# Fetching the last gather of each head step row by row through the Sync engine

## The edit

In the fourth tile of each head step GpSimd issues 15 gathers in place of 16. The rows of the sixteenth are fetched by the Sync engine: TensorE brings its 128 row numbers onto one partition (`last_ps`), VectorE copies them to `rows_last`, and the Sync engine loads them into registers 16 at a time and issues one DMA of one row (1 KB) for each, into one of three buffers. TensorE mixes these rows in with one matmul behind the first dense passes of that slot, and only this matmul signals `combined` for the fourth tile. The row numbers and the spread weights have one copy in place of three, so VectorE waits for `combined` of the tiles whose numbers it overwrites. The loads of the dense table move from the Sync engine to ScalarE's queue, and the adjacency of the next batch is loaded in four quarters.

```diff
--- before.py
+++ after.py
@@ -138,12 +138,15 @@
     gap = sb("gap", [P, T, TOPK])
     wexp = sb("wexp", [P, T, TOPK])
     wsum = sb("wsum", [P, T])
-    rows = [sb(f"rows{i}", [P, T * GATHERS], U32) for i in range(3)]
-    spread = [sb(f"spread{i}", [P, T, GATHERS, BAND]) for i in range(3)]
+    rows = sb("rows", [P, T * GATHERS], U32)
+    spread = sb("spread", [P, T, GATHERS, BAND])
     chosen = sb("chosen", [P, 2, 2, TOPK])
     lifted = sb("lifted", [P, 2, 2, TOKENS, TOPK])
     qT = [sb(f"qT{i}", [P, N]) for i in range(3)]
 
+
+    got_last = [sb(f"got_last{i}", [P, 2 * D]) for i in range(3)]
+    rows_last = [sb(f"rows_last{i}", [1, P], U32) for i in range(3)]
     got = [sb(f"got{i}", [P, GATHERS, 2 * D]) for i in range(2)]
     kv = sb("kv", [P, T, 2 * D])
     keyT = sb("keyT", [P, N])
@@ -193,6 +196,7 @@
     keyT_ps = probT_ps[:, 0:P]
     proj_ps = probT_ps[:, 0:D]
     headT_ps = score_ps[:, 0:P]
+    last_ps = score_ps[0:1, 384:384 + P]
     moved_ps = score_ps[:, 256:256 + 4 * GATHERS].rearrange("p (q g) -> p q g", q=4)
     sum_ps = comb_ps[:, 256:512].rearrange("p (i k) -> p i k", i=2)
 
@@ -218,6 +222,8 @@
     gathered = [sem(f"gathered{t}") for t in range(T)]
 
     gathered_end = [sem(f"gathered_end{i}") for i in range(PER_BAND)]
+    fetched = [sem(f"fetched{i}") for i in range(3)]
+    last_ready = sem("last_ready")
     combined, kv_copied = sem("combined"), sem("kv_copied")
     keyT_ready, keyT_copied = sem("keyT_ready"), sem("keyT_copied")
     scored, neg_ready, prob_ready = sem("scored"), sem("neg_ready"), sem("prob_ready")
@@ -260,7 +266,11 @@
             sp.dma_start(x_in[:, :, :], x[b].rearrange("(t p) d -> p t d", p=P)).then_inc(x_loaded, 16)
 
         def load_adj(b):
-            sp.dma_start(adj_i[:, :, :], adj[b].rearrange("(t p) j -> p t j", p=P)).then_inc(adj_loaded, 16)
+            sp.dma_start(adj_i[:, :, :], adj[b].rearrange("(t p) j -> p t j", p=P)).then_inc(adj_loaded, T * 16)
+
+        def load_tile(b, t):
+
+            sp.dma_start(adj_i[:, t, :], adj[b][t * P:(t + 1) * P, :]).then_inc(adj_loaded, 16)
 
         def store(b):
             sp.wait_ge(fin_ready, (b + 1) * T)
@@ -268,12 +278,20 @@
             sp.wait_ge(out_stored, (b + 1) * 16)
             sp.sem_inc(fin_free, 1)
 
-        def load_chunk(b, c, first=False):
-
-            if not (first and c < 2):
-                sp.wait_ge(dense_done, b * PASSES + (c - 1) * CHUNK)
-            k = (c % (CHUNKS // 2)) * KEYS
-            sp.dma_start(tab[c % 2][:, :, :], dense[:, k:k + KEYS, :]).then_inc(tab_loaded[c % 2], 16)
+        def fetch(s, h, reuse=True):
+            sp.wait_ge(last_ready, s + 1)
+            sp.sem_inc(held, 1)
+            if reuse:
+                sp.wait_ge(combined, s * T - T)
+                sp.sem_inc(held, 1)
+            for p0 in range(0, P, 16):
+                _, row = nc.values_load_multi_w_load_instructions(
+                    rows_last[buf(h)][0:1, p0:p0 + 16], engines=[mybir.EngineType.SP], min_val=0,
+                    max_val=GH * ROWS - 1,
+                    skip_runtime_bounds_check_because="a row number is a key of each side and a head")
+                for i in range(16):
+                    sp.dma_start(got_last[buf(h)][p0 + i:p0 + i + 1, :],
+                                 table[bass.ds(row[i], 1), :]).then_inc(fetched[buf(h)], 16)
 
         def first():
             load_x(0)
@@ -289,15 +307,17 @@
             sp.wait_ge(fold_copied, SIDES * H // 4)
 
         def batch(b, first=False, last=False):
-            if not last:
-                sp.wait_ge(x_used, b + 1)
-                load_x(b + 1)
-                sp.wait_ge(adj_cast, b + 1)
-                load_adj(b + 1)
-            for c in range(CHUNKS):
-                if c == 5 and not first:
+            for h in range(GH):
+                fetch(b * GH + h, h, reuse=not (first and h < 2))
+                if h == 0 and not last:
+                    sp.wait_ge(x_used, b + 1)
+                    load_x(b + 1)
+                    sp.wait_ge(adj_cast, b + 1)
+                if h < 2 and not last:
+                    load_tile(b + 1, 2 * h)
+                    load_tile(b + 1, 2 * h + 1)
+                if h == 2 and not first:
                     store(b - 1)
-                load_chunk(b, c, first)
             if last:
                 store(b)
 
@@ -329,11 +349,11 @@
                     pool.wait_ge(combined, slot - 1)
                     pool.sem_inc(held, 1)
                 for c in range(PER_BAND):
-                    for g in range(c, GATHERS, PER_BAND):
+                    for g in range(c, GATHERS - 1 if t == T - 1 else GATHERS, PER_BAND):
                         pool.indirect_dma_start(
                             out=got[t % 2][:, g, :], out_offset=None, in_=table,
                             in_offset=bass.IndirectOffsetOnAxis(
-                                ap=rows[buf(h)][:, t * GATHERS + g:t * GATHERS + g + 1], axis=0),
+                                ap=rows[:, t * GATHERS + g:t * GATHERS + g + 1], axis=0),
                         ).then_inc(gathered_end[c] if last and n == SLOTS - 1 else gathered[t], 16)
 
         schedule(pool, first, batch)
@@ -435,6 +455,10 @@
                 for u in range(nt):
                     mm = pe.matmul(moved_ps[:, 2 * q + u, :], lifted[:, u, q, :, :].rearrange("p e r -> p (e r)"),
                                    group_of[:, :], start=True, stop=True)
+            if t0 + nt == T:
+
+                mm = pe.matmul(last_ps, group_of[:, GATHERS - 1:GATHERS],
+                               lifted[:, nt - 1, 0, :, :].rearrange("p e r -> p (e r)"), start=True, stop=True)
             mm.then_inc(moved_ready, nt)
 
         def turn(b, k):
@@ -556,7 +580,8 @@
 
                 end = last and n == SLOTS - 1
                 if not end:
-                    pe.wait_ge(gathered[t], s * (GATHERS * 16) + GATHERS * 16)
+                    own = (GATHERS - 1 if t == T - 1 else GATHERS) * 16
+                    pe.wait_ge(gathered[t], s * own + own)
                 pe.wait_ge(spread_ready, s * T + (T if t >= 2 else 2))
                 pe.wait_ge(kv_copied, slot)
 
@@ -564,15 +589,23 @@
                 pe.wait_ge(sum_taken, b * 8 + sums)
                 for c in range(PER_BAND):
                     if end:
-                        pe.wait_ge(gathered_end[c], BANDS * 16)
+                        pe.wait_ge(gathered_end[c], (BANDS - c // (PER_BAND - 1)) * 16)
                     for j in range(BANDS):
                         g = j * PER_BAND + c
-                        mm = pe.matmul(comb_ps[j * BAND:(j + 1) * BAND, 0:2 * D], spread[buf(h)][:, t, g, :],
+                        if t == T - 1 and g == GATHERS - 1:
+                            continue
+                        mm = pe.matmul(comb_ps[j * BAND:(j + 1) * BAND, 0:2 * D], spread[:, t, g, :],
                                        got[t % 2][:, g, :], start=(c == 0), stop=(c == PER_BAND - 1))
-                mm.then_inc(combined, 1)
+                if t < T - 1:
+                    mm.then_inc(combined, 1)
 
                 a = attend_no(b, n, 0, first, last)
                 k = passes(b, k, w[0], first)
+                if t == T - 1:
+                    pe.wait_ge(fetched[buf(h)], P * 16)
+                    pe.sem_clear(fetched[buf(h)])
+                    pe.matmul(comb_ps[P - BAND:P, 0:2 * D], spread[:, t, GATHERS - 1, :], got_last[buf(h)][:, :],
+                              start=False, stop=True).then_inc(combined, 1)
                 if n == 11 and not last:
                     pe.wait_ge(q_copied, b * GH + 4)
                     transpose_xn(b * 2 + 2)
@@ -644,7 +677,7 @@
             copy(xnT, front_ps[0][:, :]).then_inc(xnT_copied, 1)
 
         def gnn_adj(b):
-            act.wait_ge(adj_loaded, b * 16 + 16)
+            act.wait_ge(adj_loaded, b * (T * 16) + T * 16)
             copy(adj_f[:, :, :], adj_i[:, :, :]).then_inc(adj_cast, 1)
 
         def gnn_hu(b):
@@ -703,6 +736,11 @@
             act.wait_ge(dense_done, past(m - 1))
             copy(wideT[k % 2][:, :], wideT_ps[:, :]).then_inc(wideT_copied, 1)
 
+        def load_chunk(c):
+
+            k = (c % (CHUNKS // 2)) * KEYS
+            act.dma_start(tab[c % 2][:, :, :], dense[:, k:k + KEYS, :]).then_inc(tab_loaded[c % 2], 16)
+
         def take_dense(b, half):
             act.wait_ge(dense_done, b * PASSES + (half + 1) * HALF_PASSES)
             act.wait_ge(z_ready, b * 2 + (half + 1))
@@ -721,6 +759,8 @@
                     take_wideT(b, k - 1)
                 elif not first:
                     take_wideT(b - 1, PASSES - 1)
+                if k >= 2 and (k - 2) % CHUNK == 0 and not (first and k == 2) and not (last and k == PASSES - 2):
+                    load_chunk((k - 2) // CHUNK + 1)
                 if k + 2 < PASSES:
                     raise_(b, k + 2)
                 elif not last:
@@ -750,6 +790,9 @@
             gnn_adj(0)
             gnn_hu(0)
```

(12 more changed lines are left out.)

## The program it belongs to

```python
x = x + gnn(layernorm(x), adj)                       # L0_gnn_ref
y = layernorm(x)
sim = einsum('pbnhd,pkhd->pbnhk', q_pk(y), pk_keys)   # two sides, 128 keys each
scores, idx = top_k(sim, 16)                         # per side
final_scores, pk_idx = top_k(all 16 x 16 sums, 16)
w, ind = softmax(final_scores), index[pk_idx] + h * 128 * 128
k = einsum('bnhk,bnhkd->bnhd', w, keys_table[ind])    # 16 rows per token and head
v = einsum('bnhk,bnhkd->bnhd', w, values_table[ind])
attn = softmax(where(causal, q @ k.T, -max))
out = concat_heads(attn @ v) @ Wo
x = x + out
```

## Baseline

| | value |
|---|---|
| median of 3 runs | 9585.9 us (9584.96 to 9593.11) |
| profiled execution | 9582.64 us, span 9580.8 us |
| busy share | PE 84%, PEld 65%, DVE 75%, ACT 51%, POOL 71% |
| chain that ended last | PE 52%, DVE 36%, issue 6%, ACT 5%, POOL 1% |
| granted TensorE clock, mean | 0.889 of full speed |
| DMA packets | 445985, 1516.88 MB |
| gathers | 7168 (16 in each of 448 slots) |

### One profiled run, no edit

The page is one execution under the profiler, slowest core; times in us unless marked ns, Lnnn a source line. Parts: engine busy times, 40 slices in busy tenths (PEclk is TensorE's granted clock), DMA queues, the critical chain, the costliest instruction groups (busy, mean ns, idle before and its releaser), DMA issues.

```text
span 9580.8 us, 181202 instructions
## 1 busy us (share of the span) xinstructions
PE 8071.9 (84%) x51232; PEld 6244.7 (65%) x51232; DVE 7214.6 (75%) x32005; ACT 4861.2 (51%) x14163; POOL 6791.3 (71%) x7177
## 2 busy tenths in 40 slices
PE   5888888888888888889888898888888888888888
PEld 4666666666666666667666676666666666666676
DVE  7787777777777777777777777777777777777775
ACT  3555445554454554545545454454554545545454
POOL 5776767767677776777767677677776767767666
PEclk7899889898898988989888898898998889988898
DMA  4554445544455544555545455455554545545454
GB/s 122 165 170 156 155 154 165 165 159 156 155 162 162 161 158 156 162 159 166 159 150 161 157 168 159 155 161 160 166 166 149 161 154 166 169 149 162 147 168 138
DMA packets 445985, 1516.88 MB, mean 158 GB/s; under 512 B 123760, under 2 KB 141552, under 8 KB 379248
## 3 DMA queue, kind: packets, MB, share of 16 engines
q0 software_dynamic: 344064, 939.98, 32.4%
q1 hardware_dynamic: 100848, 564.37, 17.0%
HBM read 1499.66 MB, written 4.19 MB: 157 GB/s over the span
## 4 chain that ended last, share of the span: by engine, by line
PE 52%; DVE 36%; issue 6%; ACT 5%; POOL 1%; DVEq 1%; DMA 0%; ACTq 0%; SPq 0%; POOLq 0%
PE dense_ps L460 20%; DVE wide L1104 10%; PE comb_ps L570 10%; PE wideT_ps L446 5%; DVE onehot L995 4%; PE front_ps L400 4%; PE score_ps L436 4%; DVE chosen L1000 3%; DVE hits L1068 3%; DVE onehot L988 3%; PE score_ps L497 2%; PE score_ps L485 2%; ACT expo L696 2%; DVE neg L1121 2%; PE probT_ps L503 2%
## 5 line engine op out<-in xcount | busy, mean ns | idle before, releaser
L333 POOL DMA_INDIRECT got<-in_table,rows x7168 | 6789.4, 947 | 2770.8 <-issue 2137.8
L460 PE MATMUL dense_ps<-tab,wideT 128*128 128x256 f32 x16384 | 3963.4, 385 | 4.7 <-ACT kv_d L631 3.8
L460 PEld LDWEIGHTS dense_ps<-tab,wideT 128*128 128x128 f32 x16384 | 3010.5, 193 | 636.2 <-issue 274.9
L1104 DVE SCALAR_TENSOR_TENSOR wide<-const_ps,rank,expo 128x128 f32<-128x128 f32 x8192 | 2303.1, 344 | 1260.1 <-PE wideT_ps L446 981.4
L696 ACT ACTIVATE expo<-sim_d,shift 128x128 f32<-128x128 f32 x8192 | 2596.6, 393 | 117.8 <-DVE wide L1104 117.2
L631 ACT ACTIVATE wideT<-wideT_ps 128x512 f32<-128x512 f32 x2048 | 1211.3, 591 | 1076.8 <-PE wideT_ps L446 1071.2
L446 PE MATMUL wideT_ps<-ident,wide 128*128 128x128 f32 x8192 | 1237.7, 274 | 117.7 <-DVE wide L1104 60.5
L446 PEld LDWEIGHTS wideT_ps<-ident,wide 128*128 128x128 f32 x8192 | 1005.9, 141 | 384.4 <-DVE wide L1104 101.4
L570 PE MATMUL comb_ps<-got,spread 128*32 128x256 f32 x14336 | 1071.5, 450 | 7.9 <-DMA got<-in_table,rows 4.1
L436 PE MATMUL score_ps<-group_of,lifted 128*128 128x16 f32 x1792 | 345.2, 330 | 550.9 <-DVE lifted L1011 550.9
L570 PEld LDWEIGHTS comb_ps<-got,spread 128*32 128x32 f32 x14336 | 479.3, 125 | 486.2 <-issue 288.5
(11 more groups left out here) (155 smaller groups left out, 8399.6 us busy)
## 6 DMA issues: line engine op xcount, KB each, us to landing
tab<-in_dense SPq DMA_DIRECT2D x512, 1024.0 KB
got<-in_table,rows POOLq DMA_INDIRECT x7168, 2.7
adj_i<-in_adj SPq DMA_DIRECT2D x16, 1024.0 KB, 8.8
x_in<-in_x SPq DMA_DIRECT2D x16, 256.0 KB
out<-fin SPq DMA_DIRECT2D x16, 256.0 KB, 6.2
tab<-in_wqpk_t SPq DMA_DIRECT2D x1, 512.0 KB, 10.7
tab<-in_keys_t SPq DMA_DIRECT2D x1, 512.0 KB, 15.8
wq_sb<-in_wq SPq DMA_DIRECT2D x1, 512.0 KB, 13.5
```

The lines of the kernel that those rows point to most:

```text
L333: pool.indirect_dma_start(out=got[t % 2][:, g, :], out_offset=None, in_=table, in_offset=bass.IndirectOffsetOnAxis(ap=rows[buf(h)][:, t * ...
L460: mm = pe.matmul(dense_ps[:, v * 2 * D:(v + 1) * 2 * D], wideT[k % 2][:, (2 * u + v) * P:(2 * u + v + 1) * P], tab[(k // CHUNK) % 2][:, (2 ...
L1104: last = dve.scalar_tensor_tensor(wide[k % 2][:, 2 * u + v, :], count_ps[:, v, :], rank1[:, 2 * half + v, key:key + 1], expo[k % 2][:, 2 * ...
```

## Measured

Change in run time: +3.6%.

The changed kernel takes 9935.1 us (median of 8 runs, 9929.07 to 9942.87) where the kernel before took 9586.9 us beside it: a ratio of 1.0364, with a 95% interval of 1.0353 to 1.0375. It is slower by 348 us, 3.1 us for each of the 112 head steps. The prediction said 9850 us and a range of 9600 to 10500.

A forecast was written before the change was run, and what follows sets the result against it. The prediction took a lockstep of TensorE and VectorE to bound the kernel. It summed 9586 - 10 (gather less) + 110 (added chain work) + 165 (late Sync engine) to about 9850 us, range 9600 to 10500.

The forecast's parts named there:

- One gather less on GpSimd buys almost nothing: GpSimd's gathers: one less in each of 112 steps frees 140 us of GpSimd and buys at most about 10 us.
- The rival: GpSimd paces the steps, the Sync engine is in time, 140 us come back: 9450 us; chance of faster 0.13.
- The work added to the chain: New work on TensorE, VectorE and ScalarE: 0.5 to 1.5 us a step, 55 to 170 us in all.
- the right suspect: Fourth tile: last combining matmul behind a dense pass, ScalarE's copy of kv no longer hidden: some 0.8 us.
- the other suspects: Turning row numbers into one partition on TensorE, about 0.33 us, and their copy on VectorE, about 0.2 us.
- The Sync engine is late by 1 to 2 us a step: Row fetch on the Sync engine: late in the shorter steps, 1 to 2 us a step on average, 110 to 220 us.
- the time that the fetch may take: From numbers to the fourth tile's request: three tiles of 21.4 us, one combination and one pass, about 70 us.

## Looking back

### Why the prediction was right, and where its sizes were off

The main cause of the loss is that the rows fetched by the Sync engine arrive after TensorE asks for them, in six of the seven head steps of a batch. The row numbers of a head step exist only at the end of the step before. From there eight loads and 128 DMAs of one row take 64.0 to 64.4 us up to the last issue, and the matmul that reads the rows (the late matmul) starts 66.1 to 67.4 us after the numbers in head steps 2 to 7. With only 64 rows to fetch it starts after 60.0 us in the third head step and after 64.0 to 66.0 us in the other five; in the first it starts after 80.3 us. The next row numbers are made behind the late matmul, so a late start delays them, and with them the next fetch. With no row fetched by the Sync engine and all else of the change in place the kernel took 9651 us, with 64 rows 9652 us, with 112 rows 9661 us, and with all 128 rows 9935 us. So the rows of the Sync engine cost 284 of the 348 us, and 16 rows (8 us) less would have cost nothing. Making the fetch 3.3 us longer, by loading the numbers 8 at a time, made the kernel 358 us slower again, in a single run.

Point by point:

- *One gather less on GpSimd buys almost nothing.* Right. Leaving out that gather alone gave a ratio of 0.9996 (0.9987 to 1.0006). GpSimd's gathers with their issue fill 93% of the span (about 8930 of 9581 us), but TensorE waits only 8 us for them, and GpSimd's waits for TensorE grew from 582 to 778 us. The rival, that GpSimd paces the steps and 140 us come back, was wrong: a busy share is not a place on the chain.
- *The work added to the chain costs 55 to 170 us, 110 in the sum.* In the range, at its lower end, and moving the matmul was the right suspect; the other suspects were not. The late matmul and its signal alone, put into the kernel before, cost 75 us (ratio 1.0077, 1.0064 to 1.0091), as much as all of the change without the Sync engine's rows (68 us). As the prediction had it, two things come with that: TensorE stands still for ScalarE's copy of `kv` in each of the 112 head steps (97 us of waits, 6 before), and the last combining matmul, which overlapped with its neighbours, runs alone (69 us of TensorE). How the 75 us divide between the two is not shown. The turn of the row numbers (0.32 to 0.53 us on TensorE) and their copy on VectorE (0.28 us) cost nothing that shows beyond it, nor do the table loads from ScalarE's queue, the quarters of the adjacency and the single copy of rows and weights taken together.
- *The Sync engine is late by 1 to 2 us a step and costs 110 to 220 us, 165 in the sum.* Right in kind, too small: 284 us. The lateness itself came out as forecast, 12.4 us a batch or 1.8 us a step, about 198 us over the 16 batches, but by luck, because two errors cancel. The fetch was put at 69 us plus landing, from 0.475 us a row and a load of 1 us that no row of the kernel before showed; it took 0.41 us a row from issue to issue and 1.23 us and a gap for a load, and the matmul starts some 66 to 67 us after the numbers. And the time that the fetch may take was put at about 70 us, from the mean slot of 21.4 us. This mean is raised by the first head step, which carries two extra attention tiles, takes 101.5 us and leaves 80.3 us for the fetch; the other six leave 60.0 to 66.0 us. So the fetch was to be late "in the shorter steps", and it is late in six of seven.
- *What that term left out* is TensorE's own pace: it had nothing for a slower one. With 128 rows in place of 64 TensorE is busy 141 us longer for the same number of matmuls (8325.6 against 8184.7 us), at a mean granted clock of 0.877 against 0.892. Where the Sync engine is not waited for, the head steps still grew by 6.1 us a batch, about 98 us in all. (Taken over the middle batches, 198 and 98 us are a little more than the 284 us measured.) The first head step is too long to be held up by the fetch, and a fetch 3.3 us longer left it at 103.7 us; yet it takes 104.0 us against 100.7 us with 64 rows, and TensorE is busy 63.1 of these us before the late matmul, against 60.0. Behind the late matmul of the third head step, where TensorE has just stood still for 6 to 7 us, 18.5 us pass in place of 16.3, with TensorE busy 16.6 us in place of 14.5, at a mean clock of 0.86 in place of 0.99. The levels are 1.2 and 2.4 GHz, so a mean of 0.75 is half of the time at each. That these two stretches are longer because of the clock is read from the busy times and not tested by a run of its own. What pulls the clock down there was not tried; with 64 rows in place of 128 it is gone.

The granted clock and the work of TensorE (columns: us, then the busy us of PE, PEld, DVE, ACT and POOL with their instructions, PEclk, DMA share, GB/s). First the second half of a first head step, in the changed kernel and in the run with 64 rows:

```profile
3820.00:3875.00 55.00, 43.22 (x228) 28.89 (x227) 34.41 (x157) 17.51 (x50) 29.36 (x31) 0.75 0.36 109
```

```profile
3721.00:3773.00 52.00, 40.25 (x226) 27.39 (x226) 34.73 (x159) 17.49 (x50) 29.85 (x32) 0.80 0.33 99
```

Then the third head step: in the changed kernel a stretch before TensorE's wait, most of the wait, and from the late matmul to the next copy of numbers, and in the run with 64 rows this last stretch alone. Both last stretches hold the same 82 matmuls:

```profile
4000.00:4017.50 17.50, 17.13 (x116) 13.98 (x114) 13.23 (x74) 10.33 (x31) 13.23 (x15) 1.00 0.54 168
4017.50:4023.80 6.30, 0.10 (x1) 0.00 (x0) 2.79 (x21) 0.00 (x0) 4.77 (x6) 0.71 0.36 107
4023.81:4041.61 17.80, 15.95 (x82) 12.67 (x83) 10.73 (x23) 9.61 (x28) 12.38 (x14) 0.88 0.56 172
```

```profile
3915.46:3931.62 16.16, 14.30 (x82) 11.62 (x83) 13.53 (x45) 9.61 (x28) 12.21 (x13) 1.00 0.52 171
```

In the profile an issue of the Sync engine is the time of its queue, not of the transfer. The Trainium skill, Perfetto Trace Analysis, "Summary: the profiler window per engine type", says that for DMAs with hardware descriptors the profiler leaves the data movement out. The trace agrees: an issue shows 0.225 us, and the landing of the last row, 1.32 us, stands in the chain as a DMA of its own.

### What to carry to other kernels

Before moving work from an engine that looks full to an idle one, ask who waits for the full one: here TensorE waited 8 us in all, and there was nothing to win. Work that moves to an idle queue gets a deadline, from when its input exists to when its result is asked for. Measure that stretch for each step of the loop, and not from the mean: here it is 60 to 66 us in six head steps and 80 us in the first, and a fetch of 66 us was late in all six. And where a signal is moved behind other work, see what another engine did under cover of that work, and what the moved instruction overlapped with: here one matmul moved behind a dense pass cost 75 us over 112 head steps.

### What the runs showed of the hardware

- A DMA of one 1 KB row with its address from a register took the Sync engine 0.225 us of queue time (0.224 at least), with 0.037 and 0.029 us of register work and gaps 0.41 us from one to the next. The larger transfers of the kernel before (256 KB of x) took 0.394 us: the price depends on the shape, and an estimate from the larger was too high.
- A load of row numbers from a tile on the core into registers took 1.229 us for 16 and 0.784 us for 8, so 0.34 us fixed and 0.056 us for each number by these two points. The Trainium skill, Runtime: NRT & Kernel Launch, "Instruction fetch mechanics", gives about 200 ns a register for register loads, which that page describes as loads from HBM. Here a number cost 77 ns in a load of 16 and 98 ns in a load of 8, and for loads from a tile the measurement decides.
- 14336 one-row DMAs beside the gathers left the gathers as they were: 947 ns of GpSimd each, before and after.
- A combining matmul among its neighbours and one by itself do not cost the same. The 14336 of the kernel before kept TensorE busy for 1071.5 us, 0.075 us each, though one of them lasts 0.450 us by the profile; the 224 that ran alone behind a dense pass kept it busy for 69.3 us, 0.31 us each.
- The granted clock fell while TensorE stood still: 1.00 before a wait of 6 us, 0.71 in it and 0.88 in the 17.8 us behind it, where the same 82 matmuls kept TensorE busy 15.95 us in place of 14.30 us at 1.00.
